# Attention and expert kernel: new order tables for the five engines, and an own table for the last batch

**Trace summary.** The page is one execution under the profiler, slowest core; times in us unless marked ns, Lnnn a source line. Parts: engine busy times, 40 slices in busy tenths (PEclk is TensorE's granted clock), DMA queues, the critical chain, the costliest instruction groups (busy, mean ns, idle before and its releaser), DMA issues.

```text
span 1199.1 us, 19170 instructions
## 1 busy us (share of the span) xinstructions
PE 1095.3 (91%) x5464; PEld 710.4 (59%) x5464; DVE 746.3 (62%) x1668; ACT 559.9 (47%) x1016; POOL 664.4 (55%) x446
## 2 busy tenths in 40 slices
PE   2798999999999999999999999999999987787985
PEld 1554467556755675567556755675577535666764
DVE  6545556756666667665766586568556738686554
ACT  5136643564356435643564365445644455232331
POOL 3046644764476447744864386538643685454452
PEclk8799899989989999999999999999899887799998
DMA  6233233423332334233423342234322454343331
GB/s 224 70 85 98 74 77 81 111 74 90 82 107 74 96 80 113 73 90 80 120 70 87 80 134 63 80 81 133 85 57 55 106 196 165 132 150 124 118 123 43
DMA packets 70886, 119.40 MB, mean 100 GB/s; under 512 B 17854, under 2 KB 18878, under 8 KB 70656
## 3 DMA queue, kind: packets, MB, share of 16 engines
q1 hardware_dynamic: 62496, 98.96, 29.8%
q0 software_dynamic: 6240, 18.68, 5.0%
q10 hardware_dynamic: 2048, 0.53, 0.2%
HBM read 50.42 MB, written 18.66 MB: 58 GB/s over the span
## 4 chain that ended last, share of the span: by engine, by line
PE 67%; DVE 8%; issue 8%; POOL 8%; ACT 3%; DMA 2%; another core or an unknown queue 1%; DVEq 1%; ACTq 0%; SPq 0%; POOLq 0%
PE jb L503 9%; PE sc L483 9%; PE jb L460 9%; PE jb L461 9%; PE jb L462 9%; PE hb L493 8%; PE sc L665 5%; POOL psum_keys L1101 5%; PE jb L516 3%; PE jb L603 2%; DVE maxima L837 2%; POOL c_lo L1105 1%; PE hb L651 1%; PE jb L588 1%
## 5 line engine op out<-in xcount | busy, mean ns | idle before, releaser
L689 ACT ACTIVATE probs<-sc 128x512 f32<-128x512 f32 x512 | 283.0, 598 | 204.3 <-PE sc L483 156.9
L837 DVE TENSOR_REDUCE maxima<-jb 128x1 f32<-128x512 f32 x512 | 321.2, 682 | 89.1 <-PE jb L503 88.2
L1101 POOL TENSOR_TENSOR psum_keys<-psum_keys,probs 128x1024 f32<-128x1024 f32 x128 | 303.3, 2384 | 121.6 <-ACT probs L689 121.6
L1101 POOL TENSOR_TENSOR psum_keys<-probs 128x1024 f32<-128x1024 f32 x64 | 152.0, 2381 | 247.3 <-ACT probs L689 219.6
L503 PE MATMUL jb<-k_stack,q_stack 96*128 96x512 f32 x512 | 194.3, 442 | 17.6 <-DVE maxima L837 6.3
L483 PE MATMUL sc<-q_stack,k_stack 98*128 98x512 f32 x512 | 196.9, 446 | 4.6 <-ACT probs L689 4.6
L503 PEld LDWEIGHTS jb<-k_stack,q_stack 96*128 96x128 f32 x512 | 93.0, 192 | 127.7 <-issue 85.3
L493 PE MATMUL hb<-probs,values 128*32 128x512 f32 x1024 | 141.9, 632 | 5.3 <-ACT probs L689 5.2
L483 PEld LDWEIGHTS sc<-q_stack,k_stack 98*128 98x128 f32 x512 | 99.0, 198 | 78.5 <-ACT probs L689 44.0
L665 PE MATMUL sc<-e_hi,heads_hi 128*128 x156 | 67.3, 432 | 0.5 <-DVE heads_raw L1073 0.5
L460 PE MATMUL jb<-c_hi,wk_hi 128*128 128x512 f32 x128 | 53.9, 421 | 14.1 <-DVE wk_lo L886 14.0
(11 more groups left out here) (226 smaller groups left out, 1917.4 us busy)
## 6 DMA issues: line engine op xcount, KB each, us to landing
k_stack<-k_hi SPq DMA_DIRECT2D x256, 64.0 KB, 2.0
q_stack<-q_hi SPq DMA_DIRECT2D x256, 64.0 KB, 2.0
stage<-in_x SPq DMA_DIRECT2D x63, 256.0 KB, 3.0
stage<-in_ctx_t SPq DMA_DIRECT2D x32, 256.0 KB, 3.0
k_stack<-k_lo SPq DMA_DIRECT2D x128, 64.0 KB, 2.0
q_stack<-q_lo SPq DMA_DIRECT2D x128, 64.0 KB, 2.0
e_lo<-in_ew SPq DMA_DIRECT2D x8, 1024.0 KB, 14.1
rows<-row SPq DMA_DIRECT2D x30, 257.5 KB, 3.4
```

The costliest lines, as they stand in the source:

```text
L689: nc.scalar.activation(probs[:, kt % 2, h, :], scs[(16 * g + n) % NSC][:], ACT.Exp, scale=SCALE)\
L837: nc.vector.tensor_reduce(maxima[g % 2][:, n:n + 1], jbs[j][:], AX.X, ALU.max).then_inc(s["mx_done"], 1)
L1101: nc.gpsimd.tensor_tensor(psum_keys[:, two, :], in0, probs[:, kt % 2, two, :], ALU.add)\
```

**Timings so far.**

| what | value |
|---|---|
| median of three runs (lowest, highest) | 1176.91 us (1176.36, 1187.41) |
| span of the profiled execution | 1199.1 us |
| TensorE busy, matmuls | 1095.3 us (91%) |
| VectorE busy | 746.3 us (62%) |
| GpSimd busy | 664.4 us (55%) |
| ScalarE busy | 559.9 us (47%) |
| mean granted TensorE clock | 0.948 |
| chain that ended last: PE, DVE, issue, POOL | 67%, 8%, 8%, 8% |

**Reference program.**

```python
x = x + jnp.tanh(g_xattn[0]) * attention(layernorm(x), ctx, ctx, Wq, bq, Wk, bk, Wv, bv, Wo, bo)
x = x + jnp.tanh(g_ffn[0]) * ffn(layernorm(x), router_w, router_b, expert_w, expert_b)

def attention(query, key, value, ...):
    ...
    scores = jnp.einsum('bhqd,bhkd->bhqk', Q, K) / jnp.sqrt(HEAD_DIM)
    attn = jax.nn.softmax(scores, axis=-1)
    ctx = jnp.einsum('bhqk,bhkd->bhqd', attn, V)
    return ctx @ Wo.T + bo

def ffn(xt, ...):
    probs = jax.nn.softmax(xt @ router_w + router_b, axis=-1)
    gate, idx = jnp.max(probs, axis=-1), jnp.argmax(probs, axis=-1)
    out_all = jnp.einsum('th,ehd->ted', xt, expert_w) + expert_b[None]
    return gate[:, None] * jnp.take_along_axis(out_all, idx[:, None, None], axis=1)[:, 0, :]
```

**Patch.** The tables of all five engines are written in another order: the steady one (ORDER), the one ahead of the first batch (OPENING) and the one behind the last (CLOSING). The last batch, b = 7, reads a table of its own, LAST, in which tokens with `^` drop out. Where one table ends and the next begins has moved too. Instructions, buffers and semaphores are the same; the turn of the PSUM banks follows the new order. The diff, with the tables of some engines left out:

```diff
 ORDER = {
     "SP": [
-        "~~RW2 ~DR1 ~~RW3 1SQ 1SK 2SQ ^DC0 2SK ^DC1 ^DC2 ^DC3 ~RW0 ~RW1 ~DR2 ~DR3 3SQ ^DX0 ^DX1 3SK ^DX2 ^DX3 DR0",
-        "^0SQ ^0SK",
+        "~~RW3 ^DC0 2SQ 2SK ^DC1 ^DC2 ~RW0 ^DC3 ~RW1 ~DR2 ~DR3 3SQ ^DX0 ^DX1 3SK ^DX2 ^DX3 ^0SQ ^0SK ^1SQ DR0 DR1 ^1SK",
+        "~RW2",
     ],
     "PE": [
-        "~OP0 ~OPb0 ~OPc0 ~OPd0 1M11 0S14 0S15 1M12 1M13 ~OP1 ~OPb1 ~OPc1 ~OPd1 1M14 1M15 V3 Vb3 Vc3 ~RT0 Vd3 1MT",
-        "0P2 ~RT1 0P3 2M0 2M1 2M2 ~RL0 0SUM 2M3 3Q 1S0 3Qb 1S1 1S2 3Qc 3Qd 1S3 1S4 0SC 3K 1S5 1S6 ~RC0 3Kb 3Kc 3Kd",
-        "1S7 2M4 1S8 1P0 2M5 1S9 2M6 2M7 2M8 2M9 1S10 2M10 2M11 2M12 1S11 ~LI0 1S12 1S13 1S14 1P1 2M13 2M14 2M15",
-        "~OP2 ~OPb2 ~OPc2 ~OPd2 1S15 ~OP3 2MT ~OPb3 ~OPc3 ~OPd3 0NM 1P2 1P3 2S0 2S1 2S2 ~RT2 2S3 1SUM 3M0 3M1 3M2",
-        "2S4 1SC 2S5 3M3 3M4 3M5 ^T4 3M6 3M7 2S6 2S7 2S8 1NM 2S9 2S10 3M8 2P0 3M9 3M10 2P1 2S11 3M11 3M12 2S12",
-        "2S13 ^T5 ^T6 ^T7 2P2 3M13 3M14 3M15 2S14 2S15 ^0Q ^0Qb ^0Qc ^0Qd ~RT3 ^0K ^0Kb ^0Kc 3MT ^0Kd ~RL1 2P3 3S0",
-        "3S1 3S2 3S3 3S4 3S5 3S6 2SUM 3S7 3P0 2SC ^0M0 ^0M1 ^0M2 3P1 ^0M3 ^0M4 3S8 ^0M5 ^0M6 3S9 3S10 3S11 ^0M7",
-        "^0M8 ^0M9 3S12 3S13 3S14 ^0M10 ^0M11 3P2 ^0M12 2NM 3S15 ^0M13 ^1Q ^1Qb ^1Qc ^0M14 ^1Qd ^0M15 ^1K ^1Kb",
-        "^1Kc ^V0 ^Vb0 ^0MT ^Vc0 ^Vd0 ^1Kd ^V1 ^Vb1 ^Vc1 ^0S0 ^Vd1 ^V2 ^Vb2 ^Vc2 ^Vd2 ^0S1 ~RC1 ^0S2 3SUM ^0S3 3P3",
-        "^1M0 ^1M1 ^0S4 ^0S5 ^1M2 3SC ^0S6 ^0P0 ~LI1 ^1M3 ^0S7 ^0S8 ^0S9 ^1M4 ^1M5 ^1M6 ^2K ^2Kb ^2Q ^2Qb ^0S10",
-        "^2Qc ^0S11 ^1M7 ^2Qd ^0S12 ^0S13 ^2Kc ^1M8 ^2Kd SA ^1M9 ^1M10 3NM ^0P1",
+        "~OP0 1M11 2Kd ~OPb0 ~OPc0 ~OPd0 1M12 0S15 ~OP1 ~RT0 1M13 ~OPb1 ~OPc1 V3 ~OPd1 Vb3 Vc3 1M14 Vd3 1M15 ~RT1 0P2 1MT",
+        "0P3 2M0 2M1 ~RL0 0SUM 3Q 1S0 1S1 3Qb 1S2 3Qc 1S3 3Qd 1S4 1S5 2M2 2M3 3K 3Kb 1S6 ~RC0 3Kc 3Kd 2M4 1S7 1S8 1P0 0SC",
+        "1S9 2M5 2M6 1S10 ~LI0 2M7 1S11 1S12 2M8 1P1 2M9 2M10 1S13 2M11 1S14 2M12 2M13 2M14 1S15 ~OP2 2M15 ~OPb2 ~OPc2",
+        "~OPd2 2MT ~OP3 ~OPb3 ~OPc3 0NM ~OPd3 2S0 ~RT2 2S1 1P2 2S2 2S3 1P3 2S4 2S5 3M0 3M1 1SUM 3M2 3M3 2S6 1SC 3M4 ^T4",
+        "3M5 2S7 2S8 3M6 1NM 3M7 3M8 2P0 2S9 2P1 2S10 2S11 3M9 2S12 3M10 3M11 ^T5 2P2 2S13 3M12 ^T6 ^T7 3M13 2S14 3M14",
+        "3M15 ^0Q ^0Qb ^0Qc ^0Qd ~RT3 ^0K 3MT ^0Kb 2S15 ^0Kc ^0Kd 2P3 3S0 3S1 2SUM 3S2 3S3 3S4 3S5 ~RL1 3S6 3P0 3S7 2SC",
+        "3P1 ^0M0 ^0M1 3S8 ^0M2 ^0M3 ^0M4 3S9 3S10 3S11 ^0M5 ^0M6 3S12 ^0M7 ^0M8 3S13 ^0M9 3P2 ^0M10 3S14 ^0M11 3S15 2NM",
+        "^0M12 ^0M13 ^1Q ^1Qb ^1Qc ^1Qd ^0M14 ^0M15 ^1K ^1Kb ^1Kc ^1Kd ^V0 ^0MT ~RC1 ^Vb0 ^Vc0 ^Vd0 ^V1 ^Vb1 ^Vc1 ^0S0",
+        "^0S1 ^Vd1 3SUM 3P3 ^V2 ^Vb2 ^0S2 ^Vc2 ^0S3 ^0S4 ^Vd2 ^0S5 ^1M0 ^0S6 ^1M1 ^1M2 ^0S7 ^1M3 ^0S8 3SC ~LI1 ^0P0 ^0P1",
+        "^1M4 ^1M5 ^0S9 ^1M6 ^2K ^1M7 ^0S10 ^1M8 ^0S11 ^2Q ^0S12 ^2Qb ^2Qc SA ^2Qd ^1M9 ^2Kb ^2Kc ^1M10 ^0S13 ^0S14 3NM",
     ],
...
     "DVE": [
-        "1MT 2M0 2M1 2M2 2M3 ~RS0 0SC 3Q ~RC0 3K ~RG0 2M4 2M5 2M6 2M7 2M8 2M9 2M10 2M11 ~LI0 2M12 2M13 2M14 2M15",
-        "~OP2 2MT ~LR2 0NM ~OP3 0NL ~LR3 ^LX0 ^LX1 3M0 3M1 3M2 1SC 3M3 3M4 3M5 3M6 ^T4 3M7 1NM ^LX2 ^LX3 1NL 3M8",
-        "3M9 3M10 3M11 3M12 ^T5 ^T6 ^T7 3M13 3M14 3M15 ^0Q 3MT ~RS1 ~RG1 ^0K 2SC ^0M0 ^0M1 ^0M2 ^0M3 ^0M4 ^0M5",
-        "^0M6 ^0M7 ^0M8 ^0M9 ^0M10 ^0M11 2NM ^0M12 ^0M13 2NL ^0M14 ^0M15 ^1Q ^0MT ^1K ~RC1 ^1M0 ^1M1 ^1M2 W0 W1",
-        "3SC ~LI1 ^1M3 ^1M4 ^1M5 ^1M6 ^1M7 ^2Q PA W6 ^1M8 ^1M9 ^1M10 PC 3NM 3NL ^2K W2 OP0 LR0 ^1M11 ^1M12 ^1M13",
-        "OP1 LR1 ^1M14 ^1M15",
+        "1M13 ~LR0 ~OP1 ~LR1 1M14 1M15 1MT 2M0 ~RS0 W0 2M1 ~RG0 2M2 3Q 2M3 ~RC0 3K 2M4 0SC 2M5 2M6 ~LI0 2M7 2M8 W1 2M9",
+        "2M10 W6 2M11 PA 2M12 2M13 2M14 2M15 2MT ~OP2 0NM ~OP3 0NL ~LR2 ~LR3 ^LX0 ^LX1 3M0 3M1 3M2 PC 3M3 1SC 3M4 3M5 ^T4",
+        "1NM 3M6 3M7 1NL ^LX2 3M8 ^LX3 3M9 3M10 3M11 ^T5 3M12 ^T6 ^T7 3M13 3M14 3M15 ^0Q 3MT ^0K 2SC ~RS1 ^0M0 ^0M1 ^0M2",
+        "^0M3 ^0M4 ^0M5 ^0M6 ^0M7 ^0M8 ^0M9 ^0M10 ^0M11 2NM ^0M12 ^0M13 2NL ^0M14 ^1Q ^0M15 ^0MT ^1K ~RC1 ^1M0 ^1M1 ~LI1",
+        "^1M2 ^1M3 3SC ^1M4 ^1M5 ^1M6 ^1M7 ~RG1 ^1M8 ^2Q ^1M9 ^1M10 3NM 3NL ^2K ^1M11 W2 OP0 ^1M12",
     ],
     "POOL": [
-        "~OP0 ~~LR1 ~2A4 ~2A5 ~3A0 ~3A1 ~3A2 ~3A3 ~3A4 ~3A5 0A0 0A1 0A2 0A3 0A4 ~OP1 ~LR0 0A5 1A0 ^C0 1A1 ^C1 ^C2",
-        "1A2 1A3 ~OP2 ^C3 ~OP3 1A4 1A5 ^LX0 ^LX1 2A0 2A1 ^LX2 ^LX3 2A2 2A3",
+        "LX3 ~2A2 ~2A3 ~2A4 ~2A5 ~3A0 ~3A1 ~3A2 ~3A3 ~3A4 ~3A5 ~OP0 0A0 0A1 ~OP1 0A2 0A3 0A4 ~LR0 0A5 1A0 ^C0 1A1 ^C1 ^C2",
+        "1A2 ~OP2 ~OP3 ^C3 1A3 1A4 1A5 ^LX0 ~LR1 ^LX1 2A0 2A1 ^LX2",
     ],
 }
...
 OPENING = {
     "SP": [
-        "^DC0 ^DC1 LW1 ^DC2 ^DC3 ^DX0 LW0 ^DX1 LC ^DX2 LW2 ^DX3 LW3 ~RW2 ^0SK ~RW3 ^0SQ",
+        "^DC0 ^DC1 ^DC2 LW1 ~RW2 ^DC3 ^DX0 LC LW0 ^DX1 ^DX2 ^DX3 LW2 ^0SK LW3 ~RW3 ^0SQ ^1SQ ^1SK",
     ],
...
     "DVE": [
-        "WT0 WT1 ^LX0 WT2 ^LX1 WT3 WT4 WT5 WT6 ^LX2 TH WT7 WT8 WT9 ^LX3 ^0K ^T4 WT10 WT11 ^T5 ^T6 ^T7 ^0Q ^0M0",
-        "^0M1 ^0M2 ^0M3 ^0M4 WT12 ^0M5 WT13 WT14 WT15 ^0M6 ^1Q ^0M7 ^0M8 ^0M9 ^0M10 ^0M11 ^0M12 ^0M13 ^0M14 ^0M15",
-        "CS ^0MT ^1K ^1M0 ^2Q ^1M1 ^1M2 ^1M3 ^1M4 ^1M5 ^1M6 ^1M7 ^1M8 ^2K ^1M9 ^1M10 ^1M11 ^1M12 ^1M13 ^1M14 ^1M15",
+        "WT0 ^LX0 WT1 WT2 WT3 WT4 ^LX1 ^0K ^LX2 ^LX3 WT5 ^T4 ^T5 WT6 ^T6 ^T7 WT7 TH WT8 WT9 ^0Q WT10 WT11 ^0M0 ^0M1 ^0M2",
+        "^0M3 WT12 ^0M4 ^0M5 WT13 WT14 ^0M6 ^1Q ^0M7 WT15 ^0M8 ^0M9 ^0M10 ^0M11 ^0M12 ^0M13 CS ^0M14 ^0M15 ^0MT ^1K ^1M0",
+        "^2Q ^1M1 ^1M2 ^1M3 ^1M4 ^1M5 ^1M6 ^1M7 ^1M8 ^1M9 ^1M10 ^1M11 ^1M12 ^2K",
     ],
...
+}
...
+LAST = {
+    "SP": [
+        "^DC0 ~~RW3 2SQ ^DC1 ^DC2 ^DC3 ~DR2 2SK ~DR3 ^DX0 ^DX1 ~RW0 ^DX2 ^DX3 ~RW1 DR0 3SQ 3SK ^0SQ ^0SK",
+    ],
+    "PE": [
+        "1M11 2Kd ~OP0 ~OPb0 ~OPc0 1M12 0S15 ~OPd0 ~OP1 ~OPb1 ~OPc1 ~OPd1 ~RT0 1M13 V3 1M14 Vb3 Vc3 1M15 Vd3 ~RT1 0P2 1MT",
+        "2M0 0P3 2M1 ~RL0 1S0 1S1 2M2 1S2 0SUM ~RC0 2M3 1S3 3K 3Q 1S4 3Qb 1S5 3Qc 1S6 1S7 1S8 3Qd 3Kb 2M4 3Kc 3Kd 1P0 1S9",
+        "1S10 2M5 2M6 1S11 2M7 1S12 0SC 2M8 2M9 1S13 1S14 2M10 2M11 2M12 1P1 2M13 2M14 2M15 ~OP2 1S15 ~OPb2 ~LI0 2MT",
+        "~OPc2 ~OPd2 ~OP3 ~OPb3 ~OPc3 2S0 ~OPd3 2S1 0NM 1P2 ~RT2 3M0 3M1 ^T4 1P3 1SUM 2S2 3M2 ^T5 2S3 2S4 3M3 2S5 1SC 3M4",
+        "3M5 3M6 3M7 2S6 2S7 2S8 2P0 1NM 3M8 ^0Q 3M9 ^T6 2S9 2S10 3M10 2P1 2S11 3M11 3M12 2S12 3M13 2S13 2S14 3M14 ~RT3",
+        "3M15 2P2 3MT ^0K 2S15 ~RL1 ^0M0 ^0M1 2P3 3S0 3S1 3S2 ^0M2 ^0Qb ^0MT 3S3 ^0Qc ^0M3 ^0Kb 2SUM 3S4 3S5 3S6 2SC ^0M4",
+        "3S7 ^0Kc ^0M5 ^V0 ^0Qd ^0M6 ^1Q ~RC1 3S8 ^0M7 ^Vb0 3S9 ^0M8 2NM 3S10 3P0 ^1Qb ^1Qc ^1Qd 3S11 ^0M9 ^Vc0 ^0M10",
+        "3S12 3P1 3S13 ^0M11 3S14 ^0Kd ^0M12 ^0M13 3S15 ~LI1 ^1K 3P2 3P3 ^Vd0 ^2Q ^V1 ^Vb1 ^Vc1 ^0S0 ^0P0 ^0M14 ^0M15",
+        "^1M0 ^Vd1 ^0S1 ^2Qb ^0S2 ^1Kb ^0S3 ^1M1 ^0S4 ^0S5 ^1M2 ^1M3 ^0S6 ^0S7 ^1Kc ^V2 ^2Qc ^0S8 ^0S9 ^0S10 ^1M4 ^1Kd",
+        "^Vb2 3SUM ^2K ^Vc2 ^1M5 ^2Qd ^0P1 ^1M6 ^0S11 ^1M7 ^2Kb 3SC ^0S12 SA ^Vd2 ^1M8 3NM ^2Kc ^0S13 ^2Kd ^T7 ^1M9 ^1M10",
+    ],
...
+    "DVE": [
+        "~LR0 ~OP1 ~LR1 ^T4 ^LX0 1M13 1M14 1M15 ^T5 1MT 2M0 2M1 ~RS0 2M2 ~RC0 ~RG0 3Q 2M3 2M4 3K 2M5 2M6 2M7 0SC 2M8 2M9",
+        "2M10 ^0Q 2M11 ^1Q 2M12 2M13 2M14 2M15 ~LI0 ^0K 2MT ~OP2 0NM ~OP3 ~LR2 0NL 3M0 3M1 3M2 3M3 1SC ^1K 3M4 3M5 3M6",
+        "3M7 ~LR3 ^LX1 3M8 1NM 3M9 3M10 1NL 3M11 ^2Q 3M12 3M13 3M14 3M15 ^0M0 3MT ~RS1 ^0M1 2SC ~RC1 ^0M2 ~RG1 ~LI1 2NM",
+        "^0M3 2NL ^0M4 ^0M5 ^T6 ^0M6 ^0M7 ^0M8 ^0M9 PA ^0M10 ^0M11 ^0M12 ^0M13 3SC W0 ^0M14 ^0M15 ^1M0 ^1M1 ^1M2 3NM ^1M3",
+        "^1M4 PC 3NL ^1M5 ^1M6 ^1M7 ^0MT ^1M8 ^1M9 W1 ^1M10 ^1M11 W6 OP0 ^1M12 LR0 ^LX2 W2 ^1M13 OP1 ^1M14 LR1 ^T7 ^LX3",
+        "^1M15 ^2K",
+    ],
+    "POOL": [
+        "LX3 ^LX0 ~2A2 ~2A3 ~2A4 ~2A5 ~3A0 ~3A1 ^C0 ~3A2 ~3A3 ~3A4 ~3A5 ~OP0 ^LX1 0A0 0A1 ~OP1 ^C1 0A2 0A3 ^C2 ^C3 ~LR0",
+        "0A4 0A5 1A0 1A1 1A2 1A3 ~OP2 ^LX2 1A4 ~OP3 ^LX3 1A5 2A0 2A1 2A2 2A3",
     ],
 }
...
 CLOSING = {
     "SP": [
-        "~DR1 ~~RW2 ~~RW3 ~DR2 W0 W1 W6 W2 W3 W4 W5 W7 ~DR3 EB ~RW0 ~RW1 ~RW2 ~RW3",
+        "W0 W1 W6 ~DR1 W2 W3 W4 ~~RW2 ~~RW3 ~DR2 W5 W7 ~DR3 EB ~RW0 ~RW1 ~RW2 ~RW3",
     ],
...
     "POOL": [
-        "~2A4 ~~LR1 ~2A5 ~OP0 ~OP1 ~3A0 ~3A1 ~3A2 ~3A3 ~3A4 ~3A5 GA0 GA1 ~OP2 ~OP3 GA2 GA3 GA4 W4 GA5 ~LR0 W5 GA6",
-        "GA7 SE0 SE1 GA8 GA9 SE2 SE3 SE4 ~LR1 SE5 GA10 GA11 GA12 SE6 GA13 GA14 SE7 SE8 SE9 SE10 GA15 GA16 GA17",
-        "GA18 SE11 GA19 SE12 SE13 SE14 GA20 SE15 GA21 SE16 GA22 GA23 GA24 GA25 SE17 SE18 SE19 SE20 GA26 SE21 SE22",
-        "GA27 GA28 GA29 GA30 SE23 SE24 GA31 GA32 GA33 SE25 SE26 SE27 GA34 GA35 SE28 SE29 SE30 GA36 SE31 GA37 GA38",
-        "SE32 SE33 SE34 SE35 SE36 SE37 SE38",
+        "~2A4 ~2A5 ~~LR1 ~3A0 ~3A1 ~3A2 ~3A3 ~3A4 ~3A5 ~OP0 ~OP1 GA0 ~OP2 GA1 GA2 GA3 GA4 W4 ~LR0 ~OP3 W5 GA5 SE0 ~LR1",
+        "GA6 SE1 GA7 GA8 SE2 SE3 GA9 SE4 GA10 SE5 GA11 SE6 GA12 SE7 GA13 GA14 SE8 SE9 GA15 GA16 SE10 GA17 SE11 SE12 GA18",
+        "GA19 SE13 SE14 GA20 SE15 GA21 GA22 SE16 GA23 SE17 SE18 GA24 GA25 GA26 SE19 SE20 GA27 SE21 SE22 GA28 SE23 SE24",
+        "GA29 GA30 GA31 SE25 SE26 SE27 GA32 SE28 GA33 GA34 SE29 GA35 SE30 GA36 GA37 SE31 SE32 GA38 SE33 SE34 SE35 SE36",
+        "SE37 SE38",
     ],
 }
...
@@ -172,7 +188,7 @@
 def bodies():
```

(16 more changed lines are left out.)

**Effect.** Change in run time: -1.6%.

The new kernel took 1158.83 us (median of four runs, 1154.4 to 1159.15), the kernel before 1181.16 us in the same comparison (four runs, 1176.36 to 1187.41). The ratio of the two is 0.9839, 95% interval [0.9807, 0.9871]: 1.6% faster, about 19 us. It is not the quotient of these two medians (0.9811); it puts the kernel before at 1177.8 us, which is where its median lay in three later comparisons (1176.83 to 1177.95). A second comparison gave 0.9853 [0.9809, 0.9896]. The forecast was 1153 us in a range of 1128 to 1176.

A forecast was written before the change was run, and what follows sets the result against it. TensorE was taken to hold the kernel in the steady batches, busy 126.52 of 130 us. Gains of 7 + 6.5 (last batch) + 9.5 + 1 = 24 us take 1176.9 to 1153 us, range 1128 to 1176.

The forecast's parts named there:

- Gathers and stores in the expert tiles: Expert tiles: sending nearly every store at once should halve TensorE's 19.1 us of waits for the heads_lo subtraction, 9.5 us.
- The early plan: Last batch: VectorE computes the plan earlier in its table, which takes away TensorE's 5.0 us wait for it.
- The sums of group 2 after four score matmuls: Last batch: these sums come after four score matmuls instead of seven, saving 1.5 of TensorE's 5.9 us wait for GpSimd.
- The opening: Ahead of the first batch: the first query projection starts before the third weight is split, worth about 1 us.
- The steady batches: Seven batches: less TensorE idle time and hidden matmul pacing, 1 us a batch, 7 us in all, either sign possible.

**Why the forecast was right, and where its sum was wrong.**

The forecast was 24 us of gain, 1153 us; the new kernel took 1158.8 us, about 19 us less than before (ratio 0.9839 [0.9807, 0.9871]). Direction and range held. The terms did not, and that their sum came within 6 us is partly luck: 9.5 us of it were put on a stage that gave nothing, while the opening gave several times the 1 us it was given.

**Main cause.** The gain is spread over the opening, the steady batches and the last batch, and none of it lies in the expert tiles. The stages are timed in two traces of the kernels (spans 1170.3 and 1157.4 us) by the last key sum of a batch, a group of TensorE matmuls that both have. Batch 0's came 9.4 us earlier; but the new table runs 13 matmuls of the next batch behind this sum that the old one runs ahead of it, which is 3.0 us at 0.23 us each, an estimate. Corrected for that, the gain is 6.4 us up to the end of batch 0, 3.0 us in the six batches behind it, 4.3 us from there to the first expert product, and 0.8 us lost in the expert tiles. The parts are fitted to each other. Each put back alone in the new kernel (1158.9 us) cost: the opening 5.7 us (1164.63), the steady batches 11.1 us (1169.97), the closing 6.3 us (1165.18). The last batch, written in the new steady order instead of its own, cost 11.1 us (1170.02); its old order was not put back alone. That is 34 us for a change worth 19. Added to the kernel before, the parts gave little: the opening a ratio of 0.9985, the closing 1.0001, last batch and closing together 0.9971; opening, last batch and closing, which is all but the steady order, 0.9926. The last step, to 0.9839, is the steady order.

**Gathers and stores in the expert tiles, forecast 9.5 us: nothing.** This is the step that failed. The forecast halved TensorE's waits for the subtraction ahead of each expert tile. It took 19.1 us of TensorE waits and two chain pieces of 4.51 and 4.97 us from the one profile there was, and put them down to stores queued behind gathers. A second profile of the same kernel had 6.4 us of waits there, and one chain piece of 4.36 us on a store. The new kernel has 4.2 us of waits and no store in its chain, but gathers of 5.03, 3.59 and 3.80 us; from the first to the last final add both orders take 131.5 us. The first profile's span, 1199.1 us, was 22 us above the kernel's median time, its clock 0.948 instead of 0.964, and ScalarE waited 21.3 us in four pieces for a releaser that the trace does not name. Span, clock and median stood on the table ahead of the forecast and were not used. With GpSimd's closing order alone put back the kernel did get 8.5 us slower (1167.38 us). That shows how tightly the engines' orders depend on each other, not what the old order had cost; with all five engines' closing put back the tiles took 131.5 us again.

**The early plan, forecast 5.0 us: supported.** The plan is what VectorE computes for the first 21 tiles. With it alone moved back behind the last group's transpose of the sums and the first weight split, the new kernel took 1164.38 us, 5.5 us more, and TensorE's wait on it rose from 1.9 to 6.5 us. The first gather (980.6 to 985.4 us) and the first expert product (1009.6 to 1014.4 us) both came 4.8 us later. How much is the plan's is less sure than 5.5: counted from the last key sum of batch 6, ahead of the edit, the product came 3.3 us later (143.7 against 140.4 us). TensorE's own longer wait, 4.6 us, explains the delay; whether the later gather by itself would have held the product is not shown.

**The sums of group 2 after four score matmuls, forecast 1.5 us: priced from the wrong row.** The 5.9 us wait on GpSimd's key sum stands ahead of the sum of group 3; the sum of group 2 waited for nothing in the kernel before. The wait ahead of group 3 went from 5.6 to 2.6 us, and back to 5.5 us when the last batch was written in the new steady order. So the own table takes about 3 us off it, by another item than the forecast named; which one is open. With the plan that is 6.1 us of waits less, against 6.5 forecast. Of this about 4.3 us show between the last key sum of batch 6 and the first expert product (141.7 against 140.4 us, with 3.0 us more work in the new one): behind the plan TensorE now waits 4.7 us for the last tile of tokens that the router reads, where it waited 4.9 us for the router's choice before. The 11.1 us of the own table are measured against the new steady order, which takes 148.6 us there and also puts the plan behind the last group's sums; they contain part of the plan's cost.

**The closing, a mechanism that the forecast did not have.** It explains why the old closing does not fit the new last batch, and no gain over the kernel before, to which the new closing alone gave a ratio of 1.0001. The new SyncE order issues the loads of the expert weights at 933.6 us, ahead of the row writes; the old one at 960.5 us when put into the new kernel. The new last table has ScalarE split a weight between exponentials, and with the old closing it waited 8.5 us for that weight while exponentials stood behind it; TensorE's product with the values then waited 10.6 us for them. The Trainium skill, PSUM — Partial Sum Buffer, section "Engine vs sequencer instructions", says that the queues of ScalarE, VectorE and GpSimd are strictly first in, first out. This trace agrees: the exponential behind the weight split started only as the split ended, 10.3 us after the one ahead of it ended.

**The opening, forecast 1 us: mis-sized.** Put back alone it cost 5.7 us, and the last key sum of batch 0 came 6.9 us later; added alone to the kernel before it brought that sum 4.7 us forward and the ratio to 0.9985. The forecast looked at the first query projection, which began only 1.0 us earlier in the new kernel (28.6 against 29.6 us). By the first key sum the new kernel was 5.3 us ahead (83.3 against 88.6 us), with one matmul of the first score pass less ahead of it. Between projection and sum TensorE's idle time fell from 7.3 to 5.8 us and its busy time from 51.8 to 48.9 us, both at a granted clock of 0.89. Which items do it is open.

**The steady batches, forecast 7 us with either sign possible: 3.0 us in the traces, 11.1 us when put back.** The forecast looked at 3.5 us of TensorE's idle time in 130 us and at pacing hidden in busy matmuls. Only the second is there. Over batches 1 to 6 TensorE was busy 692.4 of 708.6 us before and 684.3 of 705.6 us in the new kernel: idle time grew from 16.2 to 21.3 us and busy time fell by 8.1 us, at a clock of 0.99 in both. With 3597 and 3604 instructions recorded there, the gain lies in time counted as busy; what holds the matmuls in it is open. By the ratios (0.9926 against 0.9853 or 0.9839) the cost of putting them back is 9 to 10 us, and part of it is spread. The kernel before ran from 1171.05 to 1187.71 us in 22 executions of one comparison and from 1168.33 to 1183.79 in 18 of another, the new one from 1154.4 to 1159.79 in eight. The kernels with the new steady order had fewer executions, which narrows a range; but their standard deviations were smaller too, 0.8 to 2.3 us in seven sets of 4 to 7 executions against 3.0 to 3.6 us in five sets of 9 or 10 of mixed kernels with the old one. In 18 executions of the kernel before time and mean granted clock go together (correlation -0.76, clock 0.954 to 0.967). GpSimd's steady order alone is not the cause: with it new and the other four engines old the kernel took 1170.22 us. Which items of TensorE's, VectorE's, ScalarE's or SyncE's order make the pace and the spread is open.

**What to carry to other kernels.**

Compare the profiled span with the timed runs before any row is priced: the profile here, 2% above the median, held stalls that the kernel's second profile did not have. Price a wait only if a second execution has it too, and look up which item stands behind it. When a mark is to time a stage, check that the same items stand ahead of it in both tables. In a kernel whose engines follow fixed lists, undoing one engine or one stage measures how well it fits the rest, not what it brought; take both directions, part added to the old and part removed from the new, and expect them not to add up. Look for the item in one engine's list whose input another engine issues late: here a weight split between exponentials waited for nothing when its load was issued 30 us ahead (933.6 us, split at 964.0), and 8.5 us when it was issued 7 us ahead (960.5 us, split at 967.4).

**What the runs showed of the hardware.**

I had not expected the same program to vary so much: 1168.33 to 1183.79 us in 18 executions of the kernel before, with mean clocks of 0.949 to 0.970, and another order of the same instructions to vary less (four executions beside them within 4.6 us, 0.963 to 0.971).

TensorE's granted clock was low in the gap ahead of the expert tiles, where TensorE was idle in part: 0.74 from 974 to 1010 us in the new kernel, where it was busy 26.23 of 36 us, against 0.99 in the steady batches and 1.00 in the tiles between 1100 and 1150 us. In 12 us pieces it was 0.79 (busy 6.87 us, from 962 us), 0.64 (9.80), 1.00 (9.78) and 0.57 (6.65), so it does not follow the busy time of the same 12 us. The new order did not change the gap's clock: the second profile of the kernel before has 0.75 from 982.8 to 1023.3 us.
